# The norm of x1 moved from VectorE to ScalarE, and the transposition of a step's maxima moved behind the context products, in a windowed-attention and mixture-of-experts kernel

## The chip, the cores and the metric

One core of one Trainium2 chip runs the kernel. The metric is device time in microseconds (us) of one execution. Engines are called by the profile's names: PE is TensorE's matmul, PEld its weight loads, DVE is VectorE, ACT is ScalarE, POOL is GpSimd, SP is SyncE, which here only issues DMAs. L928 is line 928 of the kernel before.

## What is computed

A layer of windowed attention with 16 heads of 8 columns (windows of 64 tokens, every 32 tokens, softmax with a position bias, overlapping windows averaged), a residual and a layer norm that gives x1, then a mixture of 8 experts of which each token takes two, a residual and a second layer norm. Input and output are 32 x 256 x 128 numbers in fp32.

```python
x = layernorm(x + attention(x, Wq, bq, Wk, bk, Wv, bv, Wo, bo, pos_bias))   # x1, the "norm" below
logits = x @ router_w.T;  top2 = top_k(logits, 2);  g = sigmoid(top2); g = g / sum(g)
out = sum over e of  g_e * ((silu(x @ w_gate[e]) * (x @ w_up[e])) @ w_down[e])
x = layernorm(x + out)
```

## The kernel before

**Three stages.** Attention runs in 16 steps of two sequences (512 tokens) each. Then 71 chunks of 256 rows go through the experts. At last the results are gathered and normed a second time. Nothing reorders instructions: each engine runs the order that is written out for it by hand, and engines wait for each other by semaphores.

**A step of attention** has 9 turns, u = 0 to 8, over 7 units of two windows each. In step i, TensorE makes the turned scores of unit u of this step (L1349, L1366, L1331, into `scoret_ps`), the plain scores of unit u + 1 of the next step (L1342 the bias, L1331, into `score_ps`), the context products of unit u - 2 (L1403) and the value products of unit u - 1 (L1389 and L1383). VectorE takes the maximum of each plain score tile (`maximum`, L886), and TensorE's bias product of the next tile (L1342) waits until that maximum has been read out of `score_ps`. VectorE also divides by the softmax sums (`normalise`, L898 and L901), which context waits for. ScalarE takes the exponential of each turned score tile (L757). In turn 6, TensorE transposes all maxima of the next step (`turn_maxima`, L1428), VectorE copies them (`max_copy`, L892) and SP stores them as rows (L417).

**The loop through scratch.** In turn 1 TensorE projects q and k of step i + 2 (`project_qk`, L1284) and ScalarE copies them (L713). GpSimd splits them into two halves (`split`, L537 and L539). Eight stores go to a DRAM scratch (L293): six on SP's queue as soon as a half is split, and the last two on ScalarE's queue, behind the exponential of unit 3 (`store_half` in turn 3). When all eight have landed, SP loads `stack` (L386) and four `blocks` (L298) from scratch and behind them the next x (L351). TensorE needs blocks in turn 7 for the first scores of step i + 2 (L1331), and x for `turn_x` (L1273).

**The norm of x1.** In turn 0 TensorE projects the context of the step before (`project_out`, L1422) and VectorE adds the residual and takes mean and variance. GpSimd makes `rstd` (L548). In turn 1 VectorE's `norm` writes x1 into `rows_sb` in four instructions (L928), copies it once for the second expert (L932), and counts `rows_made`. From `rows_sb` GpSimd scatters rows to DRAM one step later (L310). VectorE also picks the two experts (`top_two`, turn 4), makes gates (turn 5) and places (turn 8).

**The last step** also starts the experts. SP's loop over chunks (`slots_in`, L469, which loads `xin`) stands behind waits for `rows_made` at 15 (L473, `KNOWN + 3`) and for a table that VectorE makes in turns 1 and 2 (`place_known_b`, L1074). TensorE transposes the first `xin` in turn 7 (`turn(0)`, L1488), ahead of that turn's context and value products.

Of the kernel before, what the change touches and what calls it, by code (L numbers as in the profile page):

```python
# [18 lines left out]
P = 128  # L19
# [17 lines left out]
TOP = 2  # L37
# [42 lines left out]
def build(nc, x, wq, bq, wk, bk, wv, bv, wo, bo, bias, bias_t, rw_t, wg, wu, wd, out):  # L80
# [8 lines left out]
    with ExitStack() as ctx:  # L89
        def sb(name, shape, dt=F32):  # L90
            return ctx.enter_context(nc.sbuf_tensor(name, shape, dt))

        def sem(name):
            return ctx.enter_context(nc.semaphore(name))
# [59 lines left out]
        mean_var = sb("mean_var", [P, TT, 2])  # L154
        ve = sb("ve", [P, TT])
        rstd = sb("rstd", [P, TT])

        tri = sb("tri", [P, P], BF16)
        ones = sb("ones", [P, P], BF16)
# [80 lines left out]
        ctx_done, ctxt_ready, wo_ps = sem("ctx_done"), sem("ctxt_ready"), sem("wo_ps")  # L240
        res_done, stats_done, mv_done = sem("res_done"), sem("stats_done"), sem("mv_done")
        ve_done, rstd_done, x1_done = sem("ve_done"), sem("rstd_done"), sem("x1_done")

        w_in, rw_in = sem("w_in"), sem("rw_in")
        w_high, w_low, w_ready = sem("w_high"), sem("w_low"), sem("w_ready")
# [41 lines left out]
        def store_half(eng, k, par, n, copies=range(C)):  # L287

            eng.wait_ge(halves, 4 * k + 2 * n + 2)
            eng.nop(nofuse=True)  # L290
            for c in copies:
                part = c % 2 if n == 0 else c // 2
                eng.dma_start(scratch[par, n, :, c, :, :].rearrange("j r t -> r j t"),  # L293
                              qk_hl[:, n, part, :]).then_inc(scratched, 16)
# [47 lines left out]
        with nc.Block() as block:  # L342
# [353 lines left out]
            def _(act):  # L696
# [42 lines left out]
                def router_sums():  # L739
# [2 lines left out]
                    act.copy(w_o[:, DM:WIDE], o_ps[:, 0:E])  # L742
                    act.copy(r_sums[:, :, :].rearrange("p a e -> p (a e)"), o_ps[:, E:3 * E]).then_inc(r_ready, 1)

                def ctx_copy(k):
                    act.wait_ge(ctx_done, NU * (k + 1))
                    after(act, wo_ps, k)
                    act.activation(ctxt_sb[:, :], ctx_ps[:, :], ACT.Identity, bias=b_v[:, :], scale=1.0).then_inc(ctxt_ready, 1)

                def step(i, par, first, last):  # L750
                    if not first:
                        ctx_copy(i - 1)
                    for u in range(NU):
                        act.wait_ge(st_ready, NU * i + u + 1)

                        after(act, pv_done, NU * i + u - 1)
                        act.activation(prob[:, (par + u) % 2, :], turned_scores(i, u)[:, :, :].rearrange("p b c -> p (b c)"),  # L757
                                       ACT.Exp).then_inc(exp_done, 1)
                        if u == 0 and first:
                            xt_copy(2, 0)  # L760
                        if u == 1 and there(i + 2):
                            qk_copy(i + 2)
                        if 2 <= u < 5 and there(i + 1):
                            v_copy(i + 1, 1 - par, u - 2)
                        if u == 3 and there(i + 2):
                            scratch_free(act, i + 2)
                            store_half(act, i + 2, par, 1, range(2, C))
                        if u == 5 and 4 <= i < 4 + E:
                            weights_high(i - 4)
                        if u == 5 and last:  # L770
                            act.wait_ge(w_low, E)
                            act.wait_ge(tables, 1)
                            weights_in(0, expert_of(0))
                    if there(i + 3):
                        xt_copy(i + 3, 1 - par)
# [56 lines left out]
                for s in range(SLOT_CHUNKS):  # L832
                    if s + 2 < SLOT_CHUNKS:
                        if s + 2 == FIRST:
                            act.wait_ge(tables, 2)
                        e = expert_of(s + 2)
                    silu(s)
                    if s + 2 < SLOT_CHUNKS:
                        high(s + 2)
                        weights_in(s + 2, e)  # L840

                for n in range(RBUF):
                    act.wait_ge(result_out[n], 16 * HT * len(range(n, SLOT_CHUNKS, RBUF)))
# [14 lines left out]
            def _(dve):  # L858
# [60 lines left out]
                        last = dve.bn_aggr(mean_var[:, t, :], stats[:, t, :])  # L919
                    last.then_inc(mv_done, 1)  # L920

                def norm(k):

                    dve.wait_ge(rstd_done, k + 1)
                    after(dve, scattered[k % 2], 16 * TOP * TT * (k // 2))
                    settle(dve)
                    for t in range(TT):
                        last = dve.tensor_scalar(rows_sb[:, k % 2, 0, t, 0:DM], res[:, t, :], mean_var[:, t, 0:1],  # L928
                                                 rstd[:, t:t + 1], ALU.subtract, ALU.mult)
                    last.then_inc(x1_done, 1)  # L930
                    dve.wait_ge(x1_done, k + 1)
                    dve.tensor_copy(rows_sb[:, k % 2, 1, :, 0:DM], rows_sb[:, k % 2, 0, :, 0:DM]).then_inc(rows_made, 1)  # L932

                def link(ins, k, n):
# [67 lines left out]
                def step(i, par, first, last):  # L1002
                    for u in range(TURNS):
                        if there(i + 1):
                            v = u if first else u + 1
                            if v < NU:
                                maximum(i + 1, 1 - par, v)
                            if u == (NU if first else NU - 1):
                                max_copy(i + 1)
                        if u == NU and there(i + 2):  # L1010
                            maximum(i + 2, par, 0)
                        if u == 0 and not first:
                            residual(i - 1, 1 - par)
                        if 1 <= u <= NU:
                            normalise(i, par, u - 1)
                        if last and u == 5:
                            places(i - 1, 1 - par)
                        if u == 1 and not first:
                            norm(i - 1)
                        if u == 6 and 4 <= i < 4 + E:  # L1020
                            weights_low(i - 4)
                        if u == 6 and i == STEPS - 2:
                            count_known(par)
                        if u == 1 and last:
                            place_known_a()
                        if u == (4 if last else 5) and not first:
                            gates(i - 1)
                        if u == (3 if last else 4) and not first:
                            top_two(i - 1)
                        if u == 2 and last:  # L1030
                            place_known_b()
                        if u == 8 and not (first or last):
                            places(i - 1, 1 - par)
# [143 lines left out]
                for s in range(SLOT_CHUNKS):  # L1177
                    if s >= LATE:
                        scale(s - LATE)
                    hidden(s)  # L1180
                    if s + 2 < SLOT_CHUNKS:
                        low(s + 2)
                    if s == 0:
                        residual(STEPS - 1, 1)
                    if s == 4:
                        norm(STEPS - 1)
                    if s == 7:
                        top_two(STEPS - 1)
                    if s == 10:
                        gates(STEPS - 1)  # L1190
                    if s == 11:
                        places(STEPS - 1, 1)
                    if s == 13:
                        count_rest((STEPS - 1) % 2)
                    if s == 14:
                        count_done()
                    if s == 15:
                        count_left()
                    if s == 16:
                        sum_left()  # L1200
                    if s == 17:
                        place_rest_a()
                    if s == 18:
                        place_rest_b()
                    if s == 19:
                        place_rest_c()
                    if s == 20:
                        place_spare()
                    if s == 21:
                        place_last()  # L1210
                    if s == 22:
                        fill_experts()
# [49 lines left out]
            def _(pe):  # L1262
# [168 lines left out]
                def step(i, par, first, last):  # L1431
                    for u in range(TURNS):
                        if u < NU:
# [6 lines left out]
                            scores_t(i, par, u)  # L1440
                            if there(i + 1) and v < NU:
                                scores(i + 1, 1 - par, v)
                        if u == (NU if first else NU - 1) and there(i + 1):
                            turn_maxima(i + 1, 1 - par)
                        if u == 0:
                            if first:
                                turn_x(2, 0)
# [14 lines left out]
                            pe.wait_ge(constants, 1)  # L1462
                        if u >= 2:
                            context(i, par, u - 2)
                        if last and u == 5:
                            ranks(i - 1)
                        if 1 <= u <= NU:
# [122 lines left out]
```

## Time and profile before

| | us |
|---|---|
| median of three runs | 760.23 (755.39 to 761.05) |
| the profiled execution | 759.69 |
| its span, first to last instruction | 757.6 |
| attention, steps 1 to 13 (one ScalarE context copy to the next) | 69.0 to 456.8 |
| last steps of attention | 456.8 to 507.1 |
| experts | about 508 to 690 |
| gather and second norm | 690 to 757.6 |

Over the span PE is busy for 82%, DVE 69%, POOL 58% and ACT 51%. A share of busy time says little here, as the stages differ: which wait ends last in a step is read from the chain of waits, and what TensorE's clock did is read from the granted clock (1.00 is 2.4 GHz, 0.50 is 1.2 GHz).

### The profile page before, as it was taken

To read this page: it belongs to the slowest core of one execution; us is meant where nothing else is said; L and a number is where in the kernel's file an instruction comes from. 1 tells how busy PE (TensorE), PEld (TensorE's weight loads), DVE (VectorE), ACT (ScalarE), POOL (GpSimd) and SP (SyncE) were. 2 spreads that over 40 slices of the span, in tenths; PEclk is the share of its full clock that TensorE was granted. 3 is DMA by queue.
4 is the path that set the end of the run, shared out by engine and by line. 5 is a ranking of instruction groups with operands and counts; after the bars stand their busy time and mean duration, and the time that the engine had idled before them with its cause. 6 is when DMAs were issued, how large, how long until landed. Compare 5 with 4: busy or idle time off the path is not lost.

```text
span 757.6 us, 32212 instructions
## 1 busy us (share of the span) xinstructions
PE 623.7 (82%) x12769; PEld 488.1 (64%) x12769; DVE 525.2 (69%) x1674; ACT 384.5 (51%) x611; POOL 439.0 (58%) x486
## 2 busy tenths in 40 slices
PE   4699899898998988998999889889999999995000
PEld 1256666566666666665666666669999999995000
DVE  6844876885786787778667767758896767664274
ACT  2252543543544544445345344347677777773076
POOL 6620443654555546546445464567777777777474
PEclk9888997998998899899789998899999999999555
DMA  6894434446346255354262552034334433331493
GB/s 156 240 279 129 129 123 149 127 117 183 94 132 192 84 148 152 117 162 146 84 188 81 147 152 63 22 98 134 98 103 147 123 111 103 111 95 53 161 408 125
DMA packets 83715, 103.46 MB, mean 137 GB/s; under 512 B 15632, under 2 KB 70288, under 8 KB 83568
## 3 DMA queue, kind: packets, MB, share of 16 engines
q1 hardware_dynamic: 67152, 70.20, 32.4%
q0 software_dynamic: 8640, 17.84, 7.1%
q10 hardware_dynamic: 7776, 13.37, 4.8%
q8 instruction: 103, 1.69, 1.0%
q14 instruction: 44, 0.36, 0.2%
HBM read 60.12 MB, written 40.79 MB: 133 GB/s over the span
## 4 chain that ended last, share of the span: by engine, by line
PE 50%; DVE 15%; DMA 11%; SPq 9%; issue 7%; POOL 4%; ACT 2%; ACTq 0%; DVEq 0%; POOLq 0%
DMA scratch<-qk_hl 5%; PE o_ps L1516 4%; DVE rows_sb L928 4%; PE ctx_ps L1516 4%; PE o_ps L1389 4%; SPq L298 4%; DMA x_sb<-in_x 3%; PE ctx_ps L1403 3%; DVE neg_max L886 3%; PE scoret_ps L1349 3%; PE both L1422 3%; PE score_ps L1342 3%; SPq L293 3%; PE score_ps L1501 2%; PE score_ps L1503 2%
## 5 line engine op out<-in xcount | busy, mean ns | idle before, releaser
L310 POOL DMA_INDIRECT slots<-rows_sb,slot_at x128 | 131.5, 1028 | 144.2 <-PE o_ps L1389 91.8
L886 DVE TENSOR_REDUCE neg_max<-score_ps 128x16 f32<-128x1024 f32 x109 | 132.8, 1218 | 71.0 <-PE score_ps L1331 69.5
L757 ACT ACTIVATE prob<-scoret_ps 128x1024 f32<-128x1024 f32 x109 | 111.7, 1025 | 109.4 <-PE scoret_ps L1331 108.3
L583 POOL DMA_INDIRECT results<-scaled_sb,result_at x142 | 136.5, 961 | 43.2 <-issue 33.8
L1389 PE MATMUL o_ps<-v_sb,prob 128*64 128x18 f32 x2048 | 77.9, 220 | 0.0
L1389 PEld LDWEIGHTS o_ps<-v_sb,prob 128*64 128x64 f32 x2048 | 75.0, 153 | 0.2
L791 ACT CAST w_slot<-wgu_sb 128x1024 fp32r x71 | 74.6, 1051 | 0.4 <-issue 0.3
L1349 PE MATMUL scoret_ps<-bias_hl,fold 128*128 128x512 f16 x218 | 70.5, 407 | 0.4 <-ACT prob L757 0.2
L1403 PE MATMUL ctx_ps<-diag,o_sb 128*64 128x64 f32 x896 | 55.6, 249 | 9.9 <-DVE o_sb L901 9.0
L1403 PEld LDWEIGHTS ctx_ps<-diag,o_sb 128*64 128x64 f32 x896 | 40.0, 150 | 32.3 <-issue 26.6
L1342 PE MATMUL score_ps<-bias_hl,fold 64*64 64x512 f16 x436 | 47.9, 430 | 14.6 <-DVE neg_max L886 14.4
L718 ACT COPY v_sb<-both 64x512 f32<-64x512 f32 (+3 forms) x128 | 56.7, 443 | 1.7
L1331 PE MATMUL score_ps<-blocks,stack 64*64 64x128 f16 x1792 | 49.3, 229 | 9.6 <-DMA blocks<-scratch 7.6
L1331 PEld LDWEIGHTS scoret_ps<-blocks,stack 64*64 64x64 f16 x1792 | 41.6, 114 | 23.2 <-issue 5.5
L1331 PE MATMUL scoret_ps<-blocks,stack 64*64 64x128 f16 x1792 | 47.3, 226 | 0.0
L898 DVE RECIPROCAL recip<-o_ps 128x16 f32<-128x16 f32 x112 | 28.2, 252 | 26.5 <-PE o_ps L1389 21.8
L1366 PE MATMUL scoret_ps<-max_rows,half 64*64 64x512 bf16 x436 | 45.1, 404 | 1.3 <-DMA max_rows<-maxt_sb 1.3
L1342 PEld LDWEIGHTS score_ps<-bias_hl,fold 64*64 64x64 f16 x436 | 12.6, 106 | 52.0 <-DVE neg_max L886 35.7
L1331 PEld LDWEIGHTS score_ps<-blocks,stack 64*64 64x64 f16 x1792 | 36.0, 115 | 14.4 <-DMA blocks<-scratch 10.2
L1501 PE MATMUL score_ps<-x_lo,w_slot 128*128 128x256 f32 x144 | 44.0, 306 | 0.0
L853 ACT ACTIVATE y_sb<-total_sb,shift,rstd 128x128 f32<-128x128 f32 x62 | 25.3, 481 | 35.3 <-issue 29.9
L928 DVE TENSOR_SCALAR rows_sb<-res,mean_var,rstd 128x128 f32<-128x128 f32 x64 | 40.3, 692 | 3.2 <-POOL rstd L548 1.6
(198 smaller groups left out, 1502.9 us busy)
## 6 DMA issues: line engine op xcount, KB each, us to landing
stack<-scratch SPq DMA_DIRECT2D x32, 512.0 KB
blocks<-scratch SPq DMA_DIRECT2D x126, 128.0 KB
scratch<-qk_hl SPq DMA_DIRECT2D x92, 128.0 KB
xin<-slots SPq DMA_DIRECT2D x71, 130.0 KB, 2.1
blocks<-results ACTq DMA_DIRECT2D x16, 512.0 KB, 10.3
scratch<-qk_hl ACTq DMA_DIRECT2D x36, 128.0 KB
x_sb<-in_x SPq DMA_DIRECT2D x16, 256.0 KB
out<-y_sb SPq DMA_DIRECT2D x16, 256.0 KB, 3.1
```

The source lines that it names most:

```text
L310: nc.gpsimd.indirect_dma_start(slots, bass.IndirectOffsetOnAxis(ap=slot_at[:, k % 2, n:n + 1], axis=0), rows_sb[:, k % 2, n // TT, n % TT, ...
L583: pool.indirect_dma_start(results, bass.IndirectOffsetOnAxis(ap=result_at[s % RBUF][:, t:t + 1], axis=0), scaled_sb[:, s % RBUF, t, :], No ...
L757: act.activation(prob[:, (par + u) % 2, :], turned_scores(i, u)[:, :, :].rearrange("p b c -> p (b c)"), ACT.Exp).then_inc(exp_done, 1)
L791: act.copy(w_slot[:, s % WBUF, :, :], wgu_sb[:, e, :, :]).then_inc(w_ready, 1)
L886: dve.tensor_reduce(neg_max[:, par, :, v, :], ps[:, :, :].rearrange("p b (h k) -> p b h k", k=W), AX_X, ALU.max, negate=True).then_inc(max ...
L928: last = dve.tensor_scalar(rows_sb[:, k % 2, 0, t, 0:DM], res[:, t, :], mean_var[:, t, 0:1], rstd[:, t:t + 1], ALU.subtract, ALU.mult)
L1331: last = pe.matmul(ps[64 * a:64 * a + 64, n, 2 * g * W:2 * (g + 1) * W], stack[k, par, a_of, g, t0:t0 + W], blocks[k, par, b_of, g, 2 * n: ...
L1342: pe.matmul(ps[64 * a:64 * a + 64, n, :], fold[64 * n:64 * n + 64, 64 * a:64 * a + 64], bias_hl[64 * n:64 * n + 64, 0, n * 512:n * 512 + 512],
L1349: pe.matmul(turned_scores(i, u)[:, n, :], fold[:, :], bias_hl[:, 1, n * 512:n * 512 + 512], start=True, stop=False, skip_group_check=True)
L1389: last = pe.matmul(o_ps[rows, cols], prob[:, (par + u) % 2, h * W:(h + 1) * W], v_sb[:, par, u, h, :, :].rearrange("p a d -> p (a d)"), st ...
L1403: last = pe.matmul(ctx_ps[rows, t0:t0 + W], o_sb[:, (par + u) % 2, a, :, :].rearrange("p h d -> p (h d)"), diag[:, e, share(t0), :], start ...
L1516: last = pe.matmul(y[:, cols], h_sb[:, s % HBUF, c, cols], wd_sb[:, e, c, :], start=(c == 0), stop=(c == 1))
```

## The change

ScalarE gets a new `norm`. It makes x1 as `res * rstd + shift1`, with `shift1 = -mean * rstd` made by one small instruction on VectorE. It runs two row tiles behind the exponential of turn 5 and two behind that of turn 6 (in the last step in turns 2 and 3; for the last step's own rows in the chunks 5 and 6 of the experts). VectorE's copy for the second expert, and with it `rows_made`, goes to turn 8 (turn 5 in the last step; chunk 8 of the experts). On TensorE, `turn_maxima` goes behind `context` of the same turn.

```diff
 scalar:
+                def norm(k, ts):
+                    if ts[0] == 0:
+                        act.wait_ge(shift1_done, k + 1)
+                        after(act, scattered[k % 2], 16 * TOP * TT * (k // 2))
+                        settle(act)
+                    for t in ts:
+                        last = act.activation(rows_sb[:, k % 2, 0, t, 0:DM], res[:, t, :], ACT.Identity,
+                                              bias=shift1[:, t:t + 1], scale=rstd[:, t:t + 1])
+                    if ts[-1] == TT - 1:
+                        last.then_inc(x1_done, 1)
...
+                        if u in ((2, 3) if last else (5, 6)) and not first:
+                            norm(i - 1, (0, 1) if u in (2, 5) else (2, 3))
...
+                    if s in (5, 6):
+                        norm(STEPS - 1, (0, 1) if s == 5 else (2, 3))
 vector:
-                def norm(k):
+                def shift_x1(k):
                     dve.wait_ge(rstd_done, k + 1)
-                    after(dve, scattered[k % 2], 16 * TOP * TT * (k // 2))
+                    after(dve, x1_done, k)
                     settle(dve)
-                    for t in range(TT):
-                        last = dve.tensor_scalar(rows_sb[:, k % 2, 0, t, 0:DM], res[:, t, :], mean_var[:, t, 0:1],
-                                                 rstd[:, t:t + 1], ALU.subtract, ALU.mult)
-                    last.then_inc(x1_done, 1)
+                    dve.scalar_tensor_tensor(out=shift1[:, :], in0=mean_var[:, :, 0], scalar=-1.0, in1=rstd[:, :],
+                                             op0=ALU.mult, op1=ALU.mult).then_inc(shift1_done, 1)
+
+                def second_rows(k):
                     dve.wait_ge(x1_done, k + 1)
+                    settle(dve)
                     dve.tensor_copy(rows_sb[:, k % 2, 1, :, 0:DM], rows_sb[:, k % 2, 0, :, 0:DM]).then_inc(rows_made, 1)
...
                         if u == 1 and not first:
-                            norm(i - 1)
+                            shift_x1(i - 1)
+                        if u == (5 if last else 8) and not first:
+                            second_rows(i - 1)
...
                     if s == 4:
-                        norm(STEPS - 1)
+                        shift_x1(STEPS - 1)
+                    if s == 8:
+                        second_rows(STEPS - 1)
 tensor:
-                        if u == (NU if first else NU - 1) and there(i + 1):
-                            turn_maxima(i + 1, 1 - par)
                         if u == 0:
...
                         if u >= 2:
                             context(i, par, u - 2)
+                        if u == (NU if first else NU - 1) and there(i + 1):
+                            turn_maxima(i + 1, 1 - par)
```

## Rows read from the trace of the kernel before

**Rows 1.** Windows: length; busy (count) PE, PEld, DVE, ACT, POOL; PEclk, DMA, GB/s.
```profile
69.00:457.00 388.00, 349.61 (x9100) 246.11 (x9104) 285.12 (x903) 178.41 (x268) 201.86 (x203) 0.91 0.45 134
...
508.00:690.00 182.00, 180.57 (x1548) 179.81 (x1548) 133.84 (x423) 135.40 (x211) 138.45 (x144) 1.00 0.37 110
```

**Rows 2.** Groups by line, 69 to 457: busy us, mean ns | idle before, releaser.
```profile
L1342 PE MATMUL score_ps<-bias_hl,fold 64*64 64x512 f16 x368 | 40.3, 428 | 11.4 <-DVE neg_max L886 11.3
L1331 PE MATMUL score_ps<-blocks,stack 64*64 64x128 f16 x1456 | 40.0, 229 | 6.5 <-DMA blocks<-scratch 5.7 <-issue 0.7
...
L928 DVE TENSOR_SCALAR rows_sb<-res,mean_var,rstd 128x128 f32<-128x128 f32 x52 | 36.9, 772 | 1.7 <-POOL rstd L548 0.3
...
L932 DVE COPY rows_sb<-rows_sb 128x512 f32<-128x512 f32 x13 | 10.7, 826 | 0.4
```

**Rows 3.** Chain of waits, 186 to 320 (steps 5, 6): start, us, piece.
```profile
195.87 2.79 DVE rows_sb L928 x4
...
213.76 0.59 PE both L1273 x4
...
221.90 1.07 PE both L1284 x2
...
229.58 4.50 DMA scratch<-qk_hl
...
236.54 4.93 DMA blocks<-scratch
...
242.18 1.11 PE both L1273 x4
...
252.95 1.07 PE both L1284 x2
```

**Rows 4.** Chain of waits, 340 to 420 (step 10): the piece ahead of the landing.
```profile
347.86 0.53 ACTq L293
```

**Rows 5.** Timeline, 196 to 207 (step 5): stores and first load.
```profile
202.34 1.60 ACTq L293 DMA_DIRECT2D scratch<-qk_hl  x2
...
205.77 0.33 SPq L386 DMA_DIRECT2D stack<-scratch  x1
```

**Rows 6.** Timeline, 224 to 236 (step 6): the same store on ScalarE's queue.
```profile
228.85 1.21 ACTq L293 DMA_DIRECT2D scratch<-qk_hl  x2
```

**Rows 7.** Timeline of PE, 211 to 217 (step 5, turn 6).
```profile
211.23 0.32 PE L1428 MATMUL both<-ident,neg_max 128*112 128x128 f32 x1 [0.87 <-DVE neg_max L886]
211.81 0.45 PE L1403 MATMUL ctx_ps<-diag,o_sb 128*64 128x64 f32 x8 [0.26 <-DVE o_sb L901]
```

**Rows 8.** Windows over the tails of steps 1 to 13, first and last of thirteen.
```profile
92.00:98.00 6.00, 5.34 (x124) 4.24 (x128) 4.34 (x18) 1.04 (x3) 0.00 (x0) 1.00 0.48 138
...
449.00:456.80 7.80, 6.30 (x119) 4.81 (x123) 4.01 (x16) 0.00 (x0) 2.78 (x3) 0.67 0.67 178
```

**Rows 9.** Timeline, 379.9 to 398 (step 11): ScalarE ahead of the last exponential.
```profile
388.88 1.02 ACT L757 ACTIVATE prob<-scoret_ps 128x1024 f32<-128x1024 f32 x1 [1.23 <-PE scoret_ps L1331]
```

**Rows 10.** Timeline, 350 to 395: VectorE's first maximum of step 11.
```profile
367.91 1.23 DVE L886 TENSOR_REDUCE neg_max<-score_ps 128x16 f32<-128x1024 f32 x1 [1.83 <-PE score_ps L1331]
```

**Rows 11.** Line L853, ScalarE's second norm: ns min/median/max.
```profile
L853 ACT ACTIVATE y_sb<-total_sb,shift,rstd x62: 477/478/493, 720.9 to 751.1; 128x128 f32<-128x128 f32 x62
```

**Rows 12.** Timeline of the last step, 483 to 507.
```profile
493.74 0.45 PE L1403 MATMUL ctx_ps<-diag,o_sb 128*64 128x64 f32 x8 [2.25 <-DVE o_sb L901]
...
494.86 0.23 DVE L1074 SCALAR_TENSOR_TENSOR first_at<-qk_f,xt_sb 128x45 int32<-128x45 f32 x1
...
496.26 8.69 SPq L469 DMA_DIRECT2D xin<-slots  x8
...
502.82 0.17 DVE L1000 CAST slot_at<-slot_f 128x8 uint32<-128x8 f32 x1
...
503.42 0.44 PE L1488 MATMUL both<-ident,xin 128*128 128x128 f32 x2
```

**Rows 13.** Page, DMA issues: KB each, us from issue to landing.
```profile
xin<-slots SPq DMA_DIRECT2D x71, 130.0 KB, 2.1
```

More of the change, by code:

```diff
@@ L156, in build @@
         rstd = sb("rstd", [P, TT])
+        shift1 = sb("shift1", [P, TT])
         tri = sb("tri", [P, P], BF16)
@@ L242, in build @@
         ve_done, rstd_done, x1_done = sem("ve_done"), sem("rstd_done"), sem("x1_done")
+        shift1_done = sem("shift1_done")
         w_in, rw_in = sem("w_in"), sem("rw_in")
```

## The prediction, made before the change was run

> **What bounds the kernel now.** I read the windows by stage first. Over the 71 chunks of the experts TensorE is busy for 180.6 of 182 us at full clock, so whatever starts that stage later ends the kernel later by as much [rows 1]. The change lies in the attention, where TensorE works 350 of 388 us in thirteen steps, 29.8 us a step, at a mean clock of 0.91; there each step has its own limit [rows 1].
>
> The groups by line say what TensorE waits for in those steps. It is idle for 11.3 us in front of the bias product of the plain scores, waiting for VectorE's maximum, and 5.7 us in front of the scores that need blocks from scratch [rows 2]. The first of these is the stall at which the change is aimed: the norm (36.9 us in thirteen steps, 2.8 each) and its copy (10.7 us, 0.8 each) stand ahead of that maximum on VectorE [rows 2].
>
> The chain of waits shows that steps differ. In step 5 it runs through the norm and then along TensorE; in step 6 it leaves VectorE out and runs from GpSimd's split over the stores to scratch and the loads of blocks back to TensorE [rows 3]. In step 10 the stores' landing is reached from ScalarE's queue, whose two stores stand behind the exponential of unit 3, which the stall holds up [rows 4]. So there are two loops of nearly one length: TensorE with VectorE, and scratch. Shortening the first alone gains until the second binds.
>
> How near is the second? In step 6 the stores land at 234.08 and TensorE turns the next x at 242.18, 8.1 us later, with the loads on the chain. In step 5 the loads are issued at 205.77 and x is turned at 213.76, 8.0 us later [rows 3, 5]. The same loads took about the same stretch in both, so in step 5 TensorE came just as they landed. A TensorE that is early there waits.
>
> The last view is the clock. Of thirteen stretches at the ends of steps six ran at 1.00 and seven at 0.50 to 0.67, so TensorE falls to 1.2 GHz in every other step or so [rows 8]. From turning x to the next projection of q and k took 8.14 us after step 5, at full clock (213.76 to 221.90), and 10.77 us after step 6, where it had fallen (242.18 to 252.95): 2.6 us for one fall [rows 3]. Before the falls TensorE waits: in turn 6 it idles 0.87 us for the last maximum and 0.26 us for the softmax division [rows 7], and in some steps again for blocks [rows 2].
>
> **The norm leaves VectorE.** Removed are 2.8 + 0.8 us from turn 1, added is one small instruction (about 0.2 us, an estimate from its size; a 128x45 one took 0.23 [rows 12]), which still waits for GpSimd's rstd as the norm did. The stall's whole 11.3 us is the most that this can give [rows 2]; nothing is the least. By the 8.0 against 8.1 us above I take it near the low end: the stall goes to turn 7, as a wait for blocks, and 1 us is gained. What could carry it further is ScalarE's pair of stores, which will be issued earlier. In step 5 they were issued at 202.34 and all had landed by 205.77, 3.4 us later; in step 6 the pair was issued at 228.85, early, and the landing came 5.2 us later, because SP's stores were still on their way [rows 3, 5, 6]. So an early pair has not meant an early landing; I keep the other end for a rival.
>
> **The clock.** If TensorE arrives early at turn 7 and waits, up to 1.25 us more idle time (11.3 over the nine or so steps that carry the stall, less what the transposition takes) stands beside the 1.13 us of turn 6. Then some of the six steps that keep the full clock will lose it. None is 0 us, all six are 6 x 2.6 = 15.6 us. I take two, 5.2 us: the idle time grows in all six, but the wait for blocks is short wherever the early stores help a little. The Trainium skill ("TensorE: Matmul & The Clock Gate", section "HAM oscillation — how this bites in real kernels") describes a loop whose work per tile is shorter than the DMA wait behind it, and in which each tile therefore starts at the half clock. The seven slow tails, the last at 0.67, look like that [rows 8]; by that rule all six others would fall too, and the sum below would be 10.4 us higher.
>
> **The turn behind the context.** The transposition waited for the last maximum, context waits for the division, and VectorE makes the maximum first and the division next. So the 0.87 and 0.26 us of idle time become one wait of about 1.13 + 0.32, and the 0.32 us transposition stands behind it, in front of the value products [rows 7]. It frees nothing. It costs 0.32 x 13 = 4.2 us if TensorE paces the end of every step and nothing if the wait for blocks covers it; as I expect that wait, I take 0.
>
> **ScalarE's norm.** Four instructions like its second norm, 4 x 0.48 = 1.9 us a step, 0.96 in each of two turns [rows 11]. In turn 5 it idles 1.23 us before the next exponential [rows 9], which covers 0.96. If that cover went, the last exponential would be late by at most 0.96 us, and its value products come in the next turn. Behind the last exponential come only the copy of x, which waits for the loads. Cost 0, at most 0.3 us a step where turns get shorter, 4 us.
>
> **The copy in turn 8.** 0.83 us now stand on VectorE ahead of the places [rows 2]. Behind these VectorE idled 1.83 us before its first maximum of the next step [rows 10]. Cost 0; without that cover TensorE's second bias product, and with it the projection that starts the scratch loop, would be late by up to 0.8 us a step, 10 us. GpSimd scatters these rows a step later and waits for the places as well, so it does not feel it.
>
> **The last step.** SP starts loading expert rows when rows_made is 15. Before, it was held by the table (ready at 494.86 + 0.23 = 495.09), issued at 496.26, 1.2 us later, and TensorE took the first rows at 503.42 [rows 12]. Now the fifteenth copy stands behind the places of turn 5, which ended at 502.99. Against this, VectorE no longer keeps TensorE waiting so long early in that step (2.25 us [rows 12]); I take 1.3 of them, between 0 and 2.25, as the norm's part. So the copy ends at 502.99 - 1.3 + 0.83 = 502.5, the first load is issued at 503.7 and lands 2.1 us later [rows 13], at 505.8. TensorE is there at 502.1 and waits 3.7 us, with the step's last context and value products and all experts queued behind it. Net 505.8 - 503.4 = +2.4 us. The least is 0, if the wait on rows_made is met earlier than I read it; with a clock fall in that wait it is 5.
>
> **The sum.** 759.69 - 1.0 + 5.2 + 2.4 = 766.3 us against the profiled execution's own 759.69, which is 0.5 below the median of the runs, 760.23.
>
> **The rivals.**
> - *The scratch loop gets shorter too.* The stall holds up ScalarE's pair of stores, and in step 10 that pair was the last to be issued before the landing [rows 4]. If it sets the landing in all stalled steps and SP's stores do not, the loop shortens by the whole stall: 759.69 - 11.3 + 2.4 = 750.8 us. It decides where the landing follows that pair. For it: the chains of steps 5 and 10. Against it: step 6, where the pair was early and the landing was not.
> - *Every tail falls to the half clock.* 759.69 - 1.0 + 15.6 + 2.4 = 776.7 us. For it: the wait for blocks meets the idle time of turn 6 in each step. Against it: the scratch loop may pick up part of the early time.
> - *Nothing moves but the stall.* The clock falls as often as now and the stall goes whole into the wait for blocks: 759.69 - 1.0 + 2.4 = 761.1 us. For it: falls come from the idle time of turn 6, which hardly changes in length.
>
> **Chances.** My forecast (a stall swallowed, one to three more falls) 0.38; only the stall moves 0.18; the scratch loop shorter 0.25; every tail falls 0.14; something else, mostly a cover that fails on VectorE or ScalarE, 0.05. About 1% (7.6 us) is what a measurement of this kernel can tell from no change. The shorter loop is nearly all faster (0.22, with 0.02 from the rest); the falls in all tails, the upper part of my forecast and the failed covers are slower (0.31); 0.45 is left between. The range 750 to 775 cuts the outer parts of the two far rivals. My own case's range is 763 to 770.
>
> **What the profile will show.** The idle time of the bias product (11.3 us) should nearly vanish, and that of the scores waiting for blocks (5.7 us) grow by several us; if it stays while the steps get shorter, the scratch loop followed. More than seven of thirteen tails should be below full clock; fewer make the forecast wrong on the fast side. The transposition should start after the context of turn 6 without a wait of its own. In the last step TensorE should idle some 3.7 us in front of the first expert transposition with SP's first load near 503.7 on the old scale. VectorE's copy in turn 8 should not push its next maximum. If a line of ScalarE's norm shows up in the chain of waits, my cover there was wrong.

## The result, and the profile after

The changed kernel takes 772.95 us (median of ten, 764.95 to 778.36) against 754.97 us (median of ten, 751.38 to 769.47): ratio 1.0205, interval 1.0151 to 1.0258. It is slower by about 2%, inside the range of 750 to 775 and above the 766.3 us forecast. Here and below, medians are over all timed runs and ratios with their intervals over the fast runs alone (those within 1.5% of their kernel's fastest), so that a ratio need not be the quotient of the two medians beside it.

The profiled execution of the change took 765.51 us, 7.4 below its kernel's median, and that of before 759.69 us, 4.7 above its own: the two profiles stand 5.8 us apart, the medians 18. So the profiles tell where the time goes, and the timed runs how much it is.

The page of the changed kernel: its span and the engines' busy time.

```profile
span 763.4 us, 32260 instructions
...
PE 639.8 (84%) x12769; PEld 500.5 (66%) x12769; DVE 483.6 (63%) x1626; ACT 408.7 (54%) x675; POOL 435.8 (57%) x486
```

The same 12769 products keep TensorE busy for 82% of the span before and for 84% now.

The windows of the changed kernel over the thirteen steps and over the experts, in the columns of [rows 1].

```profile
70.30:458.80 388.50, 361.59 (x9101) 255.51 (x9104) 246.76 (x863) 197.96 (x319) 198.57 (x203) 0.87 0.46 136
...
512.00:694.00 182.00, 180.03 (x1541) 178.65 (x1542) 131.48 (x418) 136.96 (x215) 134.66 (x141) 0.99 0.38 111
```

The experts are as before. In the thirteen steps VectorE lost 38.4 us of work and ScalarE took over 19.5, and the length hardly moved (388.5 against 388.0). Under that equal length two things changed. TensorE's idle time fell from 388.0 - 349.6 = 38.4 us to 388.5 - 361.6 = 26.9 us, by 11.5. And its busy time for the same instructions (9101 against 9100) rose from 349.6 to 361.6 us, by 12.0, at a mean clock of 0.87 instead of 0.91. In these two profiles, what the waits gave came back as slower work.

The groups by line of the changed kernel in those steps, in the columns of [rows 2].

```profile
L1427 PE MATMUL ctx_ps<-diag,o_sb 128*64 128x64 f32 x729 | 46.5, 254 | 22.2 <-DVE o_sb L919 21.9
L1366 PE MATMUL score_ps<-bias_hl,fold 64*64 64x512 f16 x368 | 42.3, 450 | 0.0
L1355 PE MATMUL score_ps<-blocks,stack 64*64 64x128 f16 x1456 | 41.3, 236 | 2.1 <-DMA blocks<-scratch 2.1
...
L754 ACT ACTIVATE rows_sb<-res,shift,rstd 128x128 f32<-128x128 f32 x52 | 22.5, 483 | 0.0
...
L952 DVE COPY rows_sb<-rows_sb 128x512 f32<-128x512 f32 x13 | 5.4, 418 | 0.0
L1452 PE MATMUL both<-ident,neg_max 128*112 128x128 f32 x13 | 4.5, 344 | 0.0
L945 DVE SCALAR_TENSOR_TENSOR shift<-mean_var,rstd 128x4 f32<-128x4 f32 x13 | 2.4, 187 | 1.8 <-POOL rstd L550 0.2
```

Three groups of the kernel before, in the same columns, over its thirteen steps: the context products, the transposition of the maxima and the turning of x.

```profile
L1403 PE MATMUL ctx_ps<-diag,o_sb 128*64 128x64 f32 x728 | 45.1, 249 | 4.1 <-DVE o_sb L901 3.4
L1428 PE MATMUL both<-ident,neg_max 128*112 128x128 f32 x13 | 4.2, 321 | 12.4 <-DVE neg_max L886 12.4
L1273 PE MATMUL both<-ident,x_sb 128*128 128x128 f32 x48 | 10.6, 360 | 0.8 <-DMA x_sb<-in_x 0.4
```

The stall of the bias product (11.4 us in [rows 2]) is gone, and the wait for blocks, which was to grow, fell from 6.5 to 2.1 us. Most of the idle time now stands in one place, 22.2 us in front of the context products (L1427), which wait for VectorE's division; before, context and transposition together had 4.1 + 12.4 = 16.5 us. The transposition (L1452) waits no more.

TensorE's timeline in turn 6 of step 5, the stretch of [rows 7], and of step 6.

```profile
210.94 0.45 PE L1427 MATMUL ctx_ps<-diag,o_sb 128*64 128x64 f32 x8 [1.43 <-DVE o_sb L919]
211.32 0.32 PE L1452 MATMUL both<-ident,neg_max 128*112 128x128 f32 x1
211.57 1.11 PE L1413 MATMUL o_ps<-v_sb,prob 128*64 128x18 f32 x32
...
238.40 0.45 PE L1427 MATMUL ctx_ps<-diag,o_sb 128*64 128x64 f32 x8 [1.49 <-DVE o_sb L919]
238.78 0.37 PE L1452 MATMUL both<-ident,neg_max 128*112 128x128 f32 x1
239.08 1.90 PE L1413 MATMUL o_ps<-v_sb,prob 128*64 128x18 f32 x32
```

Two waits, 0.87 and 0.26 us with the transposition between them [rows 7], became one of 1.43 us, unbroken and 0.30 us longer than the two together, as the transposition no longer fills part of it. Each of the thirteen steps has it, 1.43 to 1.60 us long. In step 6 the value products behind it (L1413) take 1.90 instead of 1.11 us: the clock has fallen.

Windows of the changed kernel from 24.5 to 28.0 us behind the start of a step (ScalarE's copy of the context, L762): steps 1 to 7 and 12; clock third from the right.

```profile
94.80:98.30 3.50, 3.39 (x95) 2.53 (x92) 2.25 (x11) 1.47 (x3) 0.00 (x0) 1.00 0.79 250
121.60:125.10 3.50, 3.50 (x62) 3.00 (x54) 1.41 (x2) 0.59 (x1) 0.96 (x1) 0.50 0.74 230
151.70:155.20 3.50, 3.50 (x54) 2.79 (x54) 1.77 (x3) 0.55 (x1) 0.95 (x1) 0.50 0.47 145
183.20:186.70 3.50, 3.50 (x52) 2.54 (x48) 2.28 (x4) 0.58 (x1) 1.27 (x1) 0.50 0.64 222
213.90:217.40 3.50, 3.28 (x63) 2.49 (x67) 2.51 (x9) 0.65 (x2) 1.51 (x2) 1.00 0.72 222
241.80:245.30 3.50, 3.47 (x52) 2.94 (x44) 1.55 (x2) 0.59 (x1) 1.24 (x1) 0.50 0.79 247
271.70:275.20 3.50, 3.50 (x54) 3.13 (x51) 1.58 (x3) 0.59 (x1) 1.10 (x1) 0.50 0.66 213
...
425.70:429.20 3.50, 3.38 (x83) 2.49 (x75) 2.77 (x8) 0.58 (x1) 1.34 (x2) 1.00 0.42 122
```

Only steps 1, 5 and 12 keep the full clock; the five windows left out, steps 8 to 11 and 13, are at 0.50 to 0.52. So ten tails of thirteen are slow, which means below the full clock, where before had seven.

The last step of the changed kernel, timeline, beside [rows 12]: the copy for the second expert, SP's first load, TensorE's first transposition of expert rows.

```profile
486.46 0.69 ACT L762 ACTIVATE ctxt_sb<-ctx_ps,b_v 128x512 f32<-128x512 f32 x1 [6.21 <-PE ctx_ps L1427]
...
504.43 0.43 DVE L952 COPY rows_sb<-rows_sb 128x512 f32<-128x512 f32 x1 [0.17 <-DVE slot_at L1020]
...
505.96 5.92 SPq L471 DMA_DIRECT2D xin<-slots  x6
508.40 0.56 PE L1512 MATMUL both<-ident,xin 128*128 128x128 f32 x2 [3.64 <-DMA xin<-slots]
```

The new wait for the first load is there, 3.64 us.

### The profile page after: what moved, and what is told of

The parts are those of the page before. It is cut to its first block, busy times and chain, and to the rows that moved or that the text cites. A ratio compares the mean times of both kernels' runs of the same rounds, so it can differ in the third digit from the quotient of the medians.

```text
span 763.4 us, 32260 instructions
## 1 busy us (share of the span) xinstructions
PE 639.8 (84%) x12769; PEld 500.5 (66%) x12769; DVE 483.6 (63%) x1626; ACT 408.7 (54%) x675; POOL 435.8 (57%) x486
## 4 chain that ended last, share of the span: by engine, by line
PE 57%; DVE 9%; DMA 9%; SPq 8%; issue 7%; POOL 6%; ACT 3%; ACTq 1%; DVEq 0%; another core or an unknown queue 0%; POOLq 0%
PE o_ps L1413 6%; PE ctx_ps L1427 4%; PE o_ps L1540 4%; DMA scratch<-qk_hl 4%; PE o_ps L1407 4%; PE ctx_ps L1540 4%; PE scoret_ps L1373 3%; PE both L1308 3%; PE score_ps L1366 3%; DMA x_sb<-in_x 3%; SPq L300 3%; PE both L1446 3%; SPq L295 3%; PE score_ps L1355 2%; PE score_ps L1525 2%
## 5 line engine op out<-in xcount | busy, mean ns | idle before, releaser
L312 POOL DMA_INDIRECT slots<-rows_sb,slot_at x128 | 129.5, 1012 | 151.7 <-PE o_ps L1413 99.4
L1413 PE MATMUL o_ps<-v_sb,prob 128*64 128x18 f32 x2048 | 85.6, 229 | 1.3 <-issue 1.1
L1413 PEld LDWEIGHTS o_ps<-v_sb,prob 128*64 128x64 f32 x2048 | 81.7, 165 | 3.9 <-issue 2.4
L1427 PE MATMUL ctx_ps<-diag,o_sb 128*64 128x64 f32 x896 | 57.1, 255 | 27.2 <-DVE o_sb L919 26.8
L1427 PEld LDWEIGHTS ctx_ps<-diag,o_sb 128*64 128x64 f32 x896 | 41.3, 155 | 51.5 <-issue 46.6
L1355 PE MATMUL score_ps<-blocks,stack 64*64 64x128 f16 x1792 | 51.1, 237 | 5.1 <-DMA blocks<-scratch 4.4
L1366 PE MATMUL score_ps<-bias_hl,fold 64*64 64x512 f16 x436 | 50.2, 451 | 1.6 <-DVE neg_max L904 1.4
L1355 PEld LDWEIGHTS score_ps<-blocks,stack 64*64 64x64 f16 x1792 | 37.9, 120 | 10.5 <-DMA blocks<-scratch 7.3
L814 ACT CAST x_hi<-both 128x256 fp32r<-128x256 f32 x71 | 26.4, 372 | 33.9 <-PE both L1512 33.8
L1525 PE MATMUL scoret_ps<-x_lo,w_slot 128*128 128x256 f32 x140 | 42.3, 302 | 0.0
```

Source lines behind the costliest of these rows:

```text
L312: nc.gpsimd.indirect_dma_start(slots, bass.IndirectOffsetOnAxis(ap=slot_at[:, k % 2, n:n + 1], axis=0), rows_sb[:, k % 2, n // TT, n % TT, ...
L1355: last = pe.matmul(ps[64 * a:64 * a + 64, n, 2 * g * W:2 * (g + 1) * W], stack[k, par, a_of, g, t0:t0 + W], blocks[k, par, b_of, g, 2 * n: ...
L1366: pe.matmul(ps[64 * a:64 * a + 64, n, :], fold[64 * n:64 * n + 64, 64 * a:64 * a + 64], bias_hl[64 * n:64 * n + 64, 0, n * 512:n * 512 + 512],
L1413: last = pe.matmul(o_ps[rows, cols], prob[:, (par + u) % 2, h * W:(h + 1) * W], v_sb[:, par, u, h, :, :].rearrange("p a d -> p (a d)"), st ...
L1427: last = pe.matmul(ctx_ps[rows, t0:t0 + W], o_sb[:, (par + u) % 2, a, :, :].rearrange("p h d -> p (h d)"), diag[:, e, share(t0), :], start ...
L1525: pe.matmul(out_ps, w_slot[:, w, 0, cols], x_lo[:, b, :], start=True, stop=False)
```

## The experiments

The change has two halves, and in each half one cause could be the wait or the clock that follows it. Theories: the moved transposition makes one long wait and loses the clock; the norm's early TensorE does so through a longer wait for blocks (the forecast's reason); the last step's new wait does. Below, "thirteen steps" is the stretch of the windows above, and idle is its length less TensorE's busy time.

**Each half alone.** First the change with the transposition back in its old place:

```diff
+                        if u == (NU if first else NU - 1) and there(i + 1):
+                            turn_maxima(i + 1, 1 - par)
                         if u == 0:
...
                             context(i, par, u - 2)
-                        if u == (NU if first else NU - 1) and there(i + 1):
-                            turn_maxima(i + 1, 1 - par)
```

> ScalarE's norm as in the change, but the transposition of the maxima in front of the context, as before. Against 755 us before and 773 us for the change (medians of ten runs). Theory A (the one long wait in turn 6, 1.44 us where it was 0.87 and 0.26 us with the transposition between, makes TensorE fall to the half clock): fewer tails below full clock than the change's ten of thirteen, about as many as the seven of the profile before; the last step still 3 us longer; 752 to 760 us. Theory B (the norm's move makes TensorE early, and being early makes it fall, wherever the transposition stands): about ten tails below full clock, 768 us or more.

Then the kernel before with only the transposition moved (the same four lines, the other way round):

> The transposition behind the context, the norm on VectorE as before. Theory A: one wait of 1.4 us in turn 6 of every step, ten or more tails below full clock, 765 to 772 us, without the late start of the experts. Theory B: about seven tails as before, 755 to 760 us.

The norm alone: 748.86 us against 755.80 on the same chip, ratio 0.9899 (0.9801 to 0.9998). The turn alone: 773.56 us, ratio 1.0254 (1.0182 to 1.0327). Windows and groups, first of the norm alone, then of the turn alone.

```profile
69.30:447.80 378.50, 345.70 (x9100) 242.82 (x9096) 244.63 (x860) 197.92 (x319) 198.72 (x203) 0.92 0.47 136
...
L1427 PE MATMUL ctx_ps<-diag,o_sb 128*64 128x64 f32 x728 | 44.9, 249 | 6.7 <-DVE o_sb L919 5.9
L1366 PE MATMUL score_ps<-bias_hl,fold 64*64 64x512 f16 x368 | 40.0, 425 | 0.0
L1355 PE MATMUL score_ps<-blocks,stack 64*64 64x128 f16 x1456 | 39.0, 227 | 8.2 <-DMA blocks<-scratch 8.2
...
L1297 PE MATMUL both<-ident,x_sb 128*128 128x128 f32 x48 | 10.5, 355 | 4.6 <-DMA x_sb<-in_x 4.4
```

```profile
69.90:469.80 399.90, 358.01 (x9100) 252.75 (x9100) 286.75 (x902) 178.07 (x268) 200.13 (x203) 0.89 0.45 133
...
L1403 PE MATMUL ctx_ps<-diag,o_sb 128*64 128x64 f32 x728 | 46.6, 255 | 20.7 <-DVE o_sb L901 20.3
L1342 PE MATMUL score_ps<-bias_hl,fold 64*64 64x512 f16 x368 | 40.9, 435 | 12.5 <-DVE neg_max L886 12.5
```

The norm alone takes the stall away and is about 1% faster, with an interval that ends just short of no change, at a clock no lower than before. The wait for blocks grows from 6.5 to 8.2 us and the wait for x, which is loaded behind the blocks, from 0.8 to 4.6: together 5.5 us, about half of the stall. The loads themselves come earlier too. Counted from the start of the step, in the mean of the thirteen, ScalarE's pair of stores was issued after 13.6 us before and after 12.4 us here, and SP's first load from scratch after 17.6 and after 16.5 us. The turn alone keeps the stall, has the one wait of 1.4 to 1.8 us in every step, and is 2.5% slower: its thirteen steps take 11.9 us longer than in [rows 1], and 8.4 of these are the same 9100 instructions of TensorE taking 358.0 instead of 349.6 us. The other 3.5 us are idle time. The loss comes from the transposition's place.

**The wait filled.** If the clock is what that wait costs, work put into it should bring time back. This is the change with six products of a zero matrix, which add nothing to the context, in front of the context of turn 6:

```diff
+        zero_w = sb("zero_w", [P, P], F16)
...
+                link(pool.memset(zero_w[:, :], 0.0))
...
+                        if u == NU - 1 and not first and there(i + 1):
+                            for _ in range(6):
+                                pe.matmul(ctx_ps[:, :], zero_w[:, :], bias_hl[:, 0, 0:512], start=False, stop=False,
+                                          skip_group_check=True)
                         if u >= 2:
                             context(i, par, u - 2)
```

> The whole change, with six matmuls of 512 columns with a zero matrix, added into ctx_ps, ahead of the wait of turn 6 (steps 1 to 14; about 1.3 us at full clock): they do no useful work and fill the wait. If TensorE's idle time in turn 6 is what lets the clock fall, most tails stay at full clock and the kernel gets faster although it does more: 13 steps x up to 2.6 us less a little that does not fit in the wait, 745 to 758 us. If the falls have another cause (the wait for blocks in turn 7, or what is issued rather than idle time), the tails stay slow and the fill costs or is neutral: 773 to 785 us.

It took 742.32 us against 755.80, ratio 0.9842 (0.9762 to 0.9921). Its window, groups and turn 6 of one step:

```profile
71.90:434.60 362.70, 347.75 (x9178) 239.06 (x9180) 245.07 (x860) 197.94 (x319) 198.23 (x203) 0.98 0.49 143
...
L1429 PE MATMUL ctx_ps<-diag,o_sb 128*64 128x64 f32 x728 | 41.7, 235 | 6.1 <-DVE o_sb L921 4.5
L1489 PE MATMUL ctx_ps<-bias_hl,zero_w 128*128 128x512 f16 x78 | 19.1, 381 | 0.0
...
204.25 1.47 PE L1489 MATMUL ctx_ps<-bias_hl,zero_w 128*128 128x512 f16 x6
205.96 0.45 PE L1429 MATMUL ctx_ps<-diag,o_sb 128*64 128x64 f32 x8 [0.24 <-DVE o_sb L921]
206.34 0.32 PE L1454 MATMUL both<-ident,neg_max 128*112 128x128 f32 x1
```

TensorE does 19.1 us more work, none of it of use, and the thirteen steps are 25.8 us shorter than in the change. Two tails of thirteen are slow, at 0.76 and 0.87. Less the filling, TensorE is busy 328.7 us for what took 361.6. The filling releases nothing and puts no other instruction in a new order, so what it gives comes by the clock.

The same filling in the kernel with the turn alone, and four such products ahead of the transposition in the kernel before:

> The transposition behind the context with the norm still on VectorE, and six idle matmuls (zero matrix, into ctx_ps) in the wait of turn 6. If the moved transposition costs by the clock alone, the 774 us of that move alone come down to the 751 us that the kernel before reached with the fill, 745 to 756 us. If it also costs by its place (the value products of turn 6 later, maxima and their rows later), 758 to 768 us.

> The kernel before with four of the same idle matmuls (zero matrix, into ctx_ps) ahead of the transposition of turn 6, where TensorE waited 0.87 us. If the clock is lost in turn 6 there too, the seven slow tails become fewer, each worth 2.6 us: 737 to 750 us against 755. If the wait for blocks in turn 7 is what costs the clock before, no change: 752 to 760 us.

The turn alone with filling: 751.31 us against 753.15, ratio 0.9990 (0.9948 to 1.0033), where without it stood 1.0254; three slow tails instead of eight, clock 0.97:

```profile
68.90:448.40 379.50, 351.51 (x9178) 240.94 (x9178) 283.67 (x900) 178.07 (x267) 199.78 (x203) 0.97 0.47 137
```

So the moved transposition costs by the clock and by nothing else that these runs can tell. Before with filling: 751.26 against 754.90, ratio 0.9967 (0.9882 to 1.0052), which can't be told from no change, though its thirteen steps had three slow tails and 0.97. The stall was left in (14.1 us of idle time there), and in the profile the last step ran largely at the half clock.

**The wait split again.** This is the change with VectorE dividing before it makes the last maximum, so that TensorE gets the context's input first and the transposition's after:

```diff
+                            if not first and u == NU - 2:
+                                normalise(i, par, u - 1)
                             if v < NU:
                                 maximum(i + 1, 1 - par, v)
...
-                        if 1 <= u <= NU:
+                        if 1 <= u <= NU and not (there(i + 1) and not first and u == NU - 2):
                             normalise(i, par, u - 1)
```

> The whole change, and VectorE makes the softmax division of turn 5 ahead of the last maximum, so that the context of turn 6 no longer waits behind that maximum. If the moved transposition hurts because both waits are for one VectorE sequence with the division last, the wait of 1.44 us splits in two again (context early, then up to 0.9 us for the maximum) and the tails recover in part: 755 to 766 us. If any order with the transposition behind the context loses the clock, 770 to 775 us.

It took 753.21 us against 754.90, ratio 0.9995 (0.9946 to 1.0043). Its profiled execution took 767.04 us, far above that median, with ten slow tails, so only the shape of the wait is read from it, in turn 6 of a step:

```profile
211.91 0.45 PE L1429 MATMUL ctx_ps<-diag,o_sb 128*64 128x64 f32 x8 [0.30 <-DVE o_sb L919]
212.95 0.32 PE L1454 MATMUL both<-ident,neg_max 128*112 128x128 f32 x1 [0.59 <-DVE neg_max L904]
```

The one wait of 1.43 us is 0.30 and 0.59 us, and the loss of 2% is gone without any filling. The two together are 0.89 us, so the wait is shorter as well as split; no run keeps its whole length and only splits it, and whether the unbroken stretch or the idle time of the turn as a whole costs the clock is not shown. It can't be told from the norm alone, and why its tails fall in that profile stays open.

**The last step.** The change with the copy for the second expert in turn 3 of the last step instead of turn 5:

```diff
-                        if u == (5 if last else 8) and not first:
+                        if u == (3 if last else 8) and not first:
                             second_rows(i - 1)
```

> The whole change, but in the last step the copy for the second expert, and with it rows_made, in turn 3 instead of turn 5. If the late rows_made holds SP's first load of expert rows, TensorE's 3.64 us in front of the first expert transposition shrink to under 0.5 us, and the time falls by 3 to 5 us, to 768 to 770 us. If that wait is caused by the table or by the load itself, nothing changes: 773 us.

765.58 us against 755.80, ratio 1.0189 (1.0103 to 1.0274), hardly different from the change's 1.0205. The last step's timeline and a window over its second half:

```profile
495.90 0.42 DVE L952 COPY rows_sb<-rows_sb 128x512 f32<-128x512 f32 x1
...
497.42 8.62 SPq L471 DMA_DIRECT2D xin<-slots  x8
...
506.64 0.69 PE L1512 MATMUL both<-ident,xin 128*128 128x128 f32 x2
...
497.40:511.00 13.60, 11.20 (x191) 8.64 (x187) 5.74 (x34) 3.48 (x5) 8.96 (x9) 0.64 0.47 119
```

The wait of 3.64 us is gone. This step began at 485.38 (ScalarE's copy of the context) and the change's at 486.46; counted from there the load starts 12.0 instead of 19.5 us in, 7.5 earlier, but the transposition of expert rows comes after 21.3 instead of 21.9 us, 0.7 earlier, as TensorE runs that half of the step at 0.64. No gain in time can be measured. The same edit on the norm alone, and on the change with filling:

> As the run before it, without the idle matmuls: 749 us of the norm alone less the late start of the experts, 3 to 4 us: 744 to 747 us. If the norm's gain was chance, about 755 us.

> The whole change with six idle matmuls in turn 6 and the copy of the last step in turn 3. With the clock kept, TensorE still idled 1.49 us in front of the first expert transposition; taking that away should give 1 to 3 us: 738 to 742 us against 742. If the late start is hidden behind ScalarE or VectorE there, no change.

They took 749.94 us against 754.90 (ratio 0.9956, 0.9909 to 1.0003) and 740.59 against 753.15 (no interval): neither can be told better than its partner without the edit (0.9899 and 0.9842). The first also says how far one profile can be trusted. Its thirteen steps are the code of the norm alone, and took 368.2 us at 0.95 with five slow tails, where the norm alone took 378.5 us at 0.92 with seven.

**The best version.** Norm on ScalarE, transposition in its old place, early copy, four filling products ahead of the transposition; then also four in turn 7 ahead of the scores that wait for blocks:

> ScalarE's norm, the transposition in front of the context as before, the last step's copy in turn 3, and four idle matmuls ahead of the transposition. If the three causes add (norm alone 749, late rows_made 3 to 5, clock about 8 to 15), 730 to 742 us. If TensorE, kept at full clock, only waits longer for blocks in turn 7, 742 to 749 us.

> ScalarE's norm, the transposition in front of the context, the early copy of the last step, four idle matmuls in the wait of turn 6 and four more in turn 7 ahead of the scores that wait for blocks. In the run with turn 6 alone four tails were still slow, each after 1 us or more of waiting for blocks. If those waits cause them, 730 to 738 us against 740. If the loop through scratch sets the pace by now, the fill in turn 7 gains nothing or costs what does not fit in the wait: 738 to 746 us.

740.19 us against 754.90, ratio 0.9764 (0.9628 to 0.9900), and 731.94 against 753.15, ratio 0.9787 (0.9695 to 0.9880). Both beat the two kernels of this case; they can't be told apart, nor surely from the change with filling. The windows and the wait for blocks of the first of them:

```profile
67.70:439.50 371.80, 347.25 (x9153) 239.68 (x9152) 244.31 (x861) 197.99 (x320) 199.30 (x203) 0.96 0.47 139
...
L1357 PE MATMUL score_ps<-blocks,stack 64*64 64x128 f16 x1456 | 37.8, 222 | 9.0 <-DMA blocks<-scratch 9.0
```

All together; before and after from the first section, the rest from the windows of each kernel's profile:

| kernel | ratio to before | thirteen steps, us | TensorE busy (filling) | idle | clock | slow tails |
|---|---|---|---|---|---|---|
| before | 1 | 388.0 | 349.6 | 38.4 | 0.91 | 7 |
| the change | 1.0205 | 388.5 | 361.6 | 26.9 | 0.87 | 10 |
| norm alone | 0.9899 | 378.5 | 345.7 | 32.8 | 0.92 | 7 |
| turn alone | 1.0254 | 399.9 | 358.0 | 41.9 | 0.89 | 8 |
| change, filled | 0.9842 | 362.7 | 347.8 (19.1) | 14.9 | 0.98 | 2 |
| turn alone, filled | 0.9990 | 379.5 | 351.5 (19.1) | 28.0 | 0.97 | 3 |
| before, filled | 0.9967 | 376.6 | 342.2 (13.5) | 34.4 | 0.97 | 3 |
| norm and early copy, filled | 0.9764 | 371.8 | 347.3 (13.5) | 24.6 | 0.96 | 4 |

The work of the thirteen steps is the same in all rows, and TensorE's busy time without the filling follows the clock alone: from 328.7 us at 0.98 to 361.6 at 0.87 it grows by 3.0 us for each 0.01 of mean clock, and the other rows lie within about 3 us of that line.

## Why the prediction missed the size, step by step

**The step that failed: "The turn behind the context".** It foresaw the shape rightly, one wait of about 1.13 + 0.32 us; the trace has 1.43 to 1.60. But it priced this by the transposition's own 0.32 us, 0 to 4.2 us, and took 0. Alone it costs 773.56 - 755.80 = 17.8 us (the turn alone, above). Of the 11.9 us in that profile's thirteen steps 3.5 are idle time, which the 4.2 allowed for, and 8.4 the clock, for which this step had no term. The prediction had said that TensorE waits before the clock falls, and then did not ask what the one edit that lengthens an idle stretch of TensorE in every step does to the clock. Filling the wait takes the whole loss away (1.0254 to 0.9990), and so does splitting and shortening it (1.0205 to 0.9995).

**"The norm leaves VectorE": mis-sized.** The stall's end was right (11.4 us to 0.0), its gain of 1.0 us too small. The norm alone gains 755.80 - 748.86 = 6.9 us, and in its profile TensorE's idle time falls by 38.4 - 32.8 = 5.6 us. What failed is that an early pair of stores would not mean an early landing, read from steps 5 and 6, one at each level of the clock: over thirteen steps the pair went out 1.2 us earlier and the loads 1.0 us. So the forecast and the rival "the scratch loop gets shorter too" each had half: 5.5 us of the stall came back as waits for blocks and x, and the loop followed as well. Between the filled versions on one chip the gain is 751.26 - 740.19 = 11.1 us, but there one kernel has the early copy too and the intervals are wide, so that the whole stall is not shown to be gained.

**"The clock": right in kind, wrong in cause.** Two more falls were taken, for 5.2 us; the profile has three more, and 12.0 us of slower work, 4.0 each instead of 2.6. By the line under the table the same work takes 328.7 - 2 x 3.0 = 322.7 us at the full clock, and the seven falls of before cost 349.6 - 322.7 = 26.9 us, 3.8 each (an estimate), so the price, read from one stretch of one step, was too small. The prediction's "up to 1.25 us more idle time" is the stall's 11.3 over nine steps before the 0.32 of the transposition is taken off; the sum does not use it. The forecast put the falls on the norm's early TensorE. The norm alone has no more slow tails than before (7), and in the change the wait for blocks shrank to 2.1 us; in step 6 the clock had fallen before it, at the value products of turn 6. The Trainium skill's "TensorE: Matmul & The Clock Gate" (section "HAM oscillation — how this bites in real kernels") describes tiles that each start at the half clock behind a wait for a DMA. The slow tails here agree in direction; but the wait in front of them is one for VectorE of 1.43 to 1.60 us, and steps 1, 5 and 12 kept the clock behind the same wait. The rival by which all tails fall, 776.7 us, came near the median, though not by the wait for blocks that it named.

**"The last step": right in size, its worth not measured.** A wait of 3.7 us and +2.4 us net were foretold. The wait is 3.64. Counted from the step's start (ScalarE's copy of the context, at 483.83 in the timeline of before and 486.46 after), TensorE's first expert transposition came at 503.42 - 483.83 = 19.6 us before and at 508.40 - 486.46 = 21.9 us after, 2.3 later. Taking the wait away, or the early copy in the norm alone, gave no gain that could be measured in any of three pairs; a gain of 2.4 us, 0.3%, is smaller than their intervals and is not excluded.

**"ScalarE's norm" and "The copy in turn 8": right in their costs of 0.** The norm takes 483 ns an instruction against 478 in [rows 11], the copy 0.42 us, half of the 0.83 foretold; neither lies on the chain of waits in the thirteen steps.

**The sum.** That 766.3 us came out near 772.95 is luck. The forecast gave the half with the norm -1.0 + 5.2 + 2.4 = +6.6 us, where the norm alone measured -6.9, and the moved transposition 0, where it alone measured +17.8: two errors of some 13 and 18 us that work against each other. The halves add to 10.9 us, where the medians of the change and before are 18.0 apart. As ratios 0.9899 and 1.0254 make 1.015 against 1.0205, which the intervals do not tell apart. With the transposition moved, the norm's half brings the ratio from 1.0254 to 1.0205; with the wait filled as well, from 0.9990 to 0.9842. It looks as if what a removed stall is worth here hangs on the clock being kept, but by these intervals that is not shown. The rival "nothing moves but the stall" is out, as the transposition alone moved the clock and the time.

What stays open: which steps fall. The wait is of one length in all thirteen, and ten lose the clock in the profile. The rest of the medians' distance, beyond the 5.8 us of the two profiles, is not traced; the mean clocks of the runs speak for the same cause (0.85 to 0.87 in those of the change, 0.89 to 0.93 in those of before).

## What to carry to other kernels

Before moving an instruction behind another on the engine that bounds the kernel, ask what idle stretch it used to cut and partly fill, and what the clock does behind a longer one; price that stretch, not the instruction. Where length stays equal, compare busy and idle time of the same instruction count: a stall that ends as slower work shows there at once. If a wait can't be removed, harmless work in it, or an order that splits and shortens it, can be worth more than the transfer or stall nearby.

## What the hardware showed that was not expected

Six products of a zero matrix in a wait of 1.4 us brought the kernel from 1.0205 to 0.9842 of before, though they add 19.1 us to TensorE in thirteen steps. One wait of 1.43 us a step cost 2.5% more than 0.87 and 0.26 us with a transposition of 0.32 us between them, over nearly the same stretch of the turn.
